# Attention with one decay product of 512 columns per bank, and the square of the results after the next tile's first two exponentials

## What was changed

The right factor of the decay product keeps its 16 heads side by side. The left factor becomes one matrix for the four heads of a bank: each head's three part rows get rows of their own (4 x 3 instead of 3), and the right mask holds ones only where row and head belong together. So a bank is one product with a moving operand of 512 columns. The mask of spare rows begins at row 113 instead of 122. The left parts are loaded by three transfers instead of one. ScalarE's order within a step changes as the last hunk shows.

```diff
-SPARE = P - 6
+PARTS = 3
+ONE_ROW = PARTS + 4 * PARTS
+SPARE = P - ONE_ROW
...
-            def mask(rows, out, steps):
...
+            def mask_left():
+                c.link(nc.gpsimd.memset(maskl[:, :], 0.0))
+                select(maskl[:, :], ALU.not_equal, MASKED, 1 - ONE_ROW, 1, [[-1, P]])
+                select(maskl[:, SPARE + 1:P], ALU.is_ge, MASKED, P - 2, -1, [[0, P - SPARE - 1]])
+                select(maskl[:, :], ALU.is_ge, 1.0, -ONE_ROW, 1, [[0, P]])
+                mask(0)
+
+            def mask_right():
+                c.link(nc.gpsimd.memset(maskr[:, :, :], 0.0))
+                select(maskr[:, :, :], ALU.is_gt, 1.0, ONE_ROW, -1, [[0, 4], [1, P]])
+                select(maskr[:, :, :], ALU.is_ge, 0.0, -ONE_ROW, 1, [[0, 4], [0, P]])
+                for q in range(PARTS):
+                    select(maskr[:, :, :], ALU.not_equal, 1.0, -PARTS - 4 * q, 1, [[-1, 4], [0, P]])
+                mask(1)
...
-    sp.dma_start(g.aml[c][3:6, :, :], d.am[0][:, bass.ds(b, 1), :, c * P:(c + 1) * P].rearrange(
-        "q b h t -> q (b h) t")).then_inc(g.am_in[c], 16)
-    sp.dma_start(g.amr[c][0:3, :, :], d.am[1][:, bass.ds(b, 1), :, c * P:(c + 1) * P].rearrange(
+    for q in range(PARTS):
+        at = PARTS + 4 * q
+        sp.dma_start(g.aml[c][at:at + 4, :, :], d.am[0, q, b, :, c * P:(c + 1) * P].rearrange(
+            "(a k) t -> a k t", k=4)).then_inc(g.am_in[c], 16)
+    sp.dma_start(g.amr[c][0:PARTS, :, :], d.am[1][:, bass.ds(b, 1), :, c * P:(c + 1) * P].rearrange(
...
-                for gg in range(4):
-                    h = 4 * gg + k
-                    nc.tensor.matmul(out[:, gg * P:(gg + 1) * P], aml[c][:, h, :], amr[c][:, h, :],
-                                     start=(gg == 0), stop=False, skip_group_check=True)
+                nc.tensor.matmul(out[:, :].rearrange("p (a t) -> p a t", t=P), aml[c][:, k, :],
+                                 amr[c][:, :, :].rearrange("p (a k) t -> p k a t", k=4)[:, k, :, :],
+                                 start=True, stop=False, skip_group_check=True)
...
-                if r >= 1:
-                    square(i, r - 1)
                 if not is_last:
                     exps(r + 1, 0, use(next2(r)), bank(r, next2(r)))
                     exps(r + 1, 1, use(next2(r) + 1), bank(r, next2(r) + 1))
+                if r >= 1:
+                    square(i, r - 1)
...
-                g.aml.append(c.sb(f"aml{k}", [P, NH, P], BF16))
+                g.aml.append(c.sb(f"aml{k}", [P, 4, P], BF16))
+                c.sb(f"aml_beside{k}", [P, 12, P], BF16)
```

More of the change, by code:

```diff
@@ L162, in front_stage @@
         later_in = a.sem("g_later_in")
-        maskl, maskr = [a.sb("gmask" + n, [P, P], BF16) for n in "lr"]
+        maskl, maskr = a.sb("gmaskl", [P, P], BF16), a.sb("gmaskr", [P, 4, P], BF16)
         pool_chain, masks_ready, tanh_ready = map(a.sem, ("gt_pool", "gt_masks_ready", "gt_tanh"))
@@ L167, in front_stage, with decay_masks @@
         turned_to = [x[:, S:S + P] for x in (psF[0], psF[1], psG[0])]
+        def decay_masks(g, c):
+            return ((g.aml[c][:, :, :], maskl[:, :].rearrange("p (o t) -> p o t", o=1).broadcast_to([P, 4, P])),
+                    (g.amr[c][:, :, :].rearrange("p (a k) t -> p a k t", k=4),
+                     maskr[:, :, :].rearrange("p a (o t) -> p a o t", o=1).broadcast_to([P, 4, 4, P])))
         def second_set(eng, copy):
@@ L173, in second_set @@
             eng.wait_ge(masks_ready, 2)
-            for out, rows in ((g.aml[1], maskl), (g.amr[1], maskr)):
-                copy(out[:, :, :], rows[:, :].rearrange("p (o t) -> p o t", o=1).broadcast_to([P, NH, P]))
+            for out, rows in decay_masks(g, 1):
+                copy(out, rows)
         def run(step, drain):
@@ L296, in _, with select, mask @@
             c = Chain(pool, pool_chain)
-            def mask(rows, out, steps):
[L302 to L307, removed]
+            def select(rows, compare, fill, base, sign, pattern):
+                c.link(nc.gpsimd.affine_select(out=rows, in_=rows, compare_op=compare, fill=fill, base=base,
+                                               pattern=pattern, channel_multiplier=sign))
+            def mask(n):
+                out, rows = decay_masks(g, 0)[n]
+                nc.gpsimd.tensor_copy(out, rows).then_inc(masks_ready, 1)
+            def mask_left():
[11 more added lines that the diff above has]
+                mask(1)
             def step(p):
@@ L315, in step @@
                 if p == 2:
-                    mask(maskl, g.aml[0], ((ALU.not_equal, MASKED, -5, 1, [[-1, P]], 0),
-                                           (ALU.is_ge, MASKED, P - 2, -1, [[0, P - SPARE - 1]], SPARE + 1)))
+                    mask_left()
                 if p == 3:
-                    mask(maskr, g.amr[0], ((ALU.is_gt, 1.0, 6, -1, [[1, P]], 0),))
+                    mask_right()
             run(step, lambda p: None)
@@ L530, in gates_saved @@
         yield
+LOADS = PARTS + 1
 def load_decay(sp, g, d, b, c):
-    sp.dma_start(g.aml[c][3:6, :, :], d.am[0][:, bass.ds(b, 1), :, c * P:(c + 1) * P].rearrange(
-        "q b h t -> q (b h) t")).then_inc(g.am_in[c], 16)
-    sp.dma_start(g.amr[c][0:3, :, :], d.am[1][:, bass.ds(b, 1), :, c * P:(c + 1) * P].rearrange(
+    for q in range(PARTS):
[3 more added lines that the diff above has]
+    sp.dma_start(g.amr[c][0:PARTS, :, :], d.am[1][:, bass.ds(b, 1), :, c * P:(c + 1) * P].rearrange(
         "q b h t -> q (b h) t")).then_inc(g.am_in[c], 16)
@@ L712, in decay @@
                 if k == 0:
-                    pe.wait_ge(am_in[c], 64 * i + 32 * (r // 2 + 1))
-                for gg in range(4):
-                    h = 4 * gg + k
-                    nc.tensor.matmul(out[:, gg * P:(gg + 1) * P], aml[c][:, h, :], amr[c][:, h, :],
-                                     start=(gg == 0), stop=False, skip_group_check=True)
+                    pe.wait_ge(am_in[c], 16 * LOADS * (2 * i + r // 2 + 1))
+                nc.tensor.matmul(out[:, :].rearrange("p (a t) -> p a t", t=P), aml[c][:, k, :],
+                                 amr[c][:, :, :].rearrange("p (a k) t -> p k a t", k=4)[:, k, :, :],
+                                 start=True, stop=False, skip_group_check=True)
                 lo = P - 32
```

## The program it belongs to

```python
log_fg = jnp.where(ltr, fg_mat[:, :, 1:, 1:], -jnp.inf)
log_D = log_fg + jnp.transpose(ig, (0, 1, 3, 2))
max_log_D = jnp.max(log_D, axis=-1, keepdims=True)
D = jnp.exp(log_D - max_log_D)
qk = jnp.einsum('bhsd,bhtd->bhst', qh, kh) / jnp.sqrt(jnp.asarray(dh, q.dtype))
C = qk * D
normalizer = jnp.maximum(jnp.abs(C.sum(-1, keepdims=True)), jnp.exp(-max_log_D))
Cn = C / (normalizer + EPS)
h = jnp.einsum('bhst,bhtd->bhsd', Cn, vh)
...
x = x + jnp.tanh(g_xattn[0]) * _L0_xattn_ref(_layernorm(x, axis=-1), ctx_2048, ctx_2048, ...)
x = x + jnp.tanh(g_ffn[0]) * _L0_ffn_ref(_layernorm(x, axis=-1), ...)
```

## Where the time went without the edit

| what | before |
|---|---|
| time, median of 3 runs | 768.2 us (764.73 to 770.99) |
| span of the profiled execution | 765.4 us |
| PE, DVE, ACT, POOL busy over the span | 90%, 67%, 53%, 51% |
| 200 to 250 us: PE, DVE, ACT, POOL busy, of 50 us | 44.05, 38.41, 31.52, 40.69 |
| L716 decay products, 512 of them | 51.7 us busy |
| L820 exponentials, 128 of them | 596 ns each |
| L844 square, length in the stretch shown | 0.60 us |
| L901 weighings, 128 of them | 681 ns each |

### Profiler output for the unedited kernel

The page is one execution under the profiler, slowest core; times in us unless marked ns, Lnnn a source line. Parts: engine busy times, 40 slices in busy tenths (PEclk is TensorE's granted clock), DMA queues, the critical chain, the costliest instruction groups (busy, mean ns, idle before and its releaser), DMA issues.

```text
span 765.4 us, 19439 instructions
## 1 busy us (share of the span) xinstructions
PE 688.8 (90%) x7407; PEld 601.5 (79%) x7408; DVE 509.7 (67%) x1010; ACT 408.6 (53%) x848; POOL 391.6 (51%) x592
## 2 busy tenths in 40 slices
PE   0777798899899987999999999999999999999994
PEld 0554577777677766888899988999999999999992
DVE  4759578988877889764378894434666767667640
ACT  0677466676566765544453232223666566665651
POOL 2410487888888875321123352133257667576643
PEclk9999799999999999999999999999999999999996
DMA  7885555456545512777522313315588879888844
GB/s 249 285 278 192 143 176 159 134 154 197 159 140 175 174 68 111 276 274 257 192 75 91 109 56 110 97 57 177 185 240 225 243 236 232 249 228 249 235 95 55
DMA packets 90217, 134.62 MB, mean 176 GB/s; under 512 B 16704, under 2 KB 43840, under 8 KB 90144
## 3 DMA queue, kind: packets, MB, share of 16 engines
q1 hardware_dynamic: 73472, 106.04, 42.4%
q0 software_dynamic: 7168, 17.04, 11.2%
q10 hardware_dynamic: 9504, 10.55, 4.3%
HBM read 92.06 MB, written 33.95 MB: 165 GB/s over the span
## 4 chain that ended last, share of the span: by engine, by line
PE 70%; DVE 8%; ACT 4%; issue 3%; POOL 3%; DMA 1%; POOLq 0%; ACTq 0%; DVEq 0%
PE psH L1319 32%; PE psY L1339 16%; PE psQ L731 4%; PE ring L748 4%; PE psO L776 3%; PE ring L716 2%; PE ring L742 2%; ACT dec L820 2%; DVE dec L901 2%; PE psT L1299 2%; PE psR L1366 2%; ACT sq L844 1%; PE psT L1374 1%; POOL out L1842 1%; DMA out<-ystage,sidx 1%
## 5 line engine op out<-in xcount | busy, mean ns | idle before, releaser
L1319 PE MATMUL psH<-xh,w13h 128*128 128x256 f32 (+1 forms) x768 | 220.7, 287 | 0.8 <-issue 0.8
L1319 PE MATMUL psH<-xh,w13l 128*128 128x256 f32 (+1 forms) x768 | 215.4, 280 | 0.0
L1319 PE MATMUL psH<-xl,w13h 128*128 128x256 f32 (+1 forms) x768 | 215.1, 280 | 0.0
L1810 POOL TENSOR_TENSOR hl<-sg,hh 128x256 fp32r<-128x256 f32 (+1 forms) x96 | 78.7, 832 | 179.7 <-ACT hh L1442 179.2
L1319 PEld LDWEIGHTS psH<-xh,w13h 128*128 128x128 f32 (+1 forms) x768 | 138.0, 180 | 9.2 <-issue 8.3
L1319 PEld LDWEIGHTS psH<-xl,w13h 128*128 128x128 f32 (+1 forms) x768 | 138.3, 180 | 0.8
L1319 PEld LDWEIGHTS psH<-xh,w13l 128*128 128x128 f32 (+1 forms) x768 | 138.0, 180 | 0.0
L1573 DVE TENSOR_TENSOR sg<-sg,psH 128x256 f32<-128x256 f32 (+1 forms) x96 | 40.0, 416 | 97.9 <-ACT sg L1437 97.9
L1437 ACT ACTIVATE sg<-psH 128x256 f32<-128x256 f32 (+1 forms) x96 | 36.4, 379 | 128.6 <-PE psH L1319 127.9
L901 DVE SCALAR_TENSOR_TENSOR dec<-psQ,dec 128x512 f32<-128x512 f32 x128 | 79.4, 681 | 36.2 <-PE psQ L731 36.2
L820 ACT ACTIVATE dec<-ring 128x512 f32<-128x512 f32 x128 | 71.2, 596 | 19.3 <-PE ring L719 18.7
(11 more groups left out here) (229 smaller groups left out, 1398.5 us busy)
## 6 DMA issues: line engine op xcount, KB each, us to landing
raw<-w13T SPq DMA_DIRECT2D x64, 352.0 KB, 4.5
gcT<-ctxT ACTq DMA_DIRECT2D x8, 1024.0 KB, 6.0
kT<-ctxT SPq DMA_DIRECT2D x16, 512.0 KB, 4.4
ctxs<-ctx SPq DMA_DIRECT2D x16, 512.0 KB, 3.8
xn<-xnorm SPq DMA_DIRECT2D x16, 512.0 KB, 4.0
out<-xres SPq DMA_DIRECT2D x16, 512.0 KB, 4.9
raw<-w2T SPq DMA_DIRECT2D x16, 512.0 KB, 4.1
qst<-qT_all SPq DMA_DIRECT2D x14, 512.0 KB, 5.2
```

What stands on the lines that cost most here:

```text
L1319: last = nc.tensor.matmul(psH[m][0:n, v, :], w[wp][:, c, col:col + n], x[xp][:, c, :], start=(c == 0 and k == 0), stop=(c == DC - 1 and k ...
L1810: nc.gpsimd.tensor_tensor(hs[u.p][1][0:n, m, :], sg[0:n, m, :], hs[u.p][0][0:n, m, :].bitcast(F32), ALU.subtract).then_inc(hl_ready, 1)
```

## Timing with the edit

Slower: a run takes 0.84% more time than it did.

| what | before | after |
|---|---|---|
| time, median of 9 runs each | 767.31 us | 774.35 us |
| ratio, 95% interval | | 1.0084 [1.0063, 1.0105] |
| span of the profiled execution | 765.4 us | 772.2 us |
| first weighing starts | 85.62 us | 87.49 us |
| first to second weighing | 5.74 us | 7.04 us |

The kernel became slower by 0.84%, about 6.4 us by that ratio. "Weighing" is the first of a tile's four weighings; their starts are read from the trace of each kernel and split the span into stretches that can be compared.

The account below looks back on a forecast made before the run. Attention's chain round each tile, TensorE nearly full beside it, was taken to decide about 90 to 290 us. About 2.7 us gained over 31 tiles, masks under 1 us either way, made 3 us less: 765 us, range 757 to 771.

Parts of the forecast that it names:

- the product and the reordering: Attention tiles: one decay product per bank and an earlier value product together save 0.45 us per tile at best.
- a late square that takes back most: ScalarE's square ends about 1.1 us later, leaving a gain of 0.09 us per tile on average.
- The mechanism of the state product: Odd tiles: VectorE's take frees the accumulator at about 215.95 instead of 214.83; the state product would be ready near 215.2.
- One product of 512 columns, 0.16 us less per bank: Decay bank between values and queries: one product estimated at 0.24 us replaces four taking 0.40 us.
- The value product 0.3 us earlier in every tile: After VectorE's weighings: ScalarE's exponential no longer stands behind the square, freeing the value product 0.3 us earlier.
- Odd steps 0.2 us slower, even ones 0.37 faster: Attention tiles: steps with a state product lose 0.2 us, others gain 0.37; about 2.7 us gained for 31 tiles.
- Gate work hides the late square, statistics give it back: VectorE: tiles with gate work give a little more gain; those with statistics of the next stage give it back.
- The front stage under 1 us: Front stage: the masks are worth under 1 us either way.
- VectorE as the limit in every tile: VectorE, idle about 1 us per tile before its take, limits every tile: 0.25 us each, 776 us; slower-by-over-1% chance 0.11.

## Review

### Why the prediction was wrong

The prediction was 765 us, range 757 to 771, with the product and the reordering worth up to 0.45 us a tile and a late square that takes back most. Measured were 774.35 us, outside the range and on the other side.

**The main cause** is the late square. ScalarE squares a tile's results, and only then may VectorE read them out of the accumulator; that reading is called the take here. On every odd step but the first, TensorE's state product must wait until VectorE has taken the results of tile r-2. In the changed kernel these waits are 7.1 us in all, in the kernel before 1.9. With the square put back alone the kernel took 767.93 us, ratio 1.0018; with only the square moved, in the old kernel, 770.59 us, ratio 1.0057. The square late on even steps alone, the ones whose take the state product needs, gave 773.2 us, ratio 1.0080, with 7.2 us of waits; late on odd steps alone it gave 768.81 us, 1.0017 and 1.8 us.

The late take costs in two ways. Eight odd steps, in which the first weighing still waits for the queries, became 0.2 to 0.5 us longer each by the state product, 3.3 us in all. In four more, those into tiles 15, 17, 29 and 31 (counted from 0), VectorE has work for the next stage behind the take and no idle time before the next weighings, so the late take reaches them directly: these steps became 0.4 to 1.1 us longer, 3.5 us in all. The other steps gave 2.2 us back, 1.2 of them in the steps into tiles 19 and 30.

The mechanism of the state product stood in the prediction: it had the accumulator freed about 1.1 us later, and measured were 1.1 in the stretch shown and 1.0 in plain tiles. That this number fits is partly luck. It had the square 1.1 us later and the take right behind it; the square came 1.3 us later, and in the kernel before the take had stood 0.29 us behind it, because it followed VectorE's own weighings. What failed were the gains set against it, the size of the loss on odd steps, the steps in which VectorE has other work, and one cost that was passed over.

**One product of 512 columns, 0.16 us less per bank: measured 0.** The prediction set the 0.40 us that four products span against 0.24 us for the one, which is twice the 120 ns by which a row of 512 columns is longer than one of 256; the row of 512 columns itself was 400 ns long. So the one side held the fixed part of a product's length and the other did not, and that part overlaps with the next product: rows of 128 columns were 225 ns long on average, but only 56 ns apart. The four products of 128 columns stood 56 ns apart, start to start (median of 354 pairs in the trace before), and the corner came 152 ns after the last: 320 ns. The one product stands 322 ns ahead of the corner. The Trainium skill, "TensorE: Matmul & The Clock Gate", section "Back-to-back issue gap", has N/2.4 + 2.5 ns between isolated products; an estimate by it is 56 ns for 128 columns and 216 for 512. The same section gives about 81 and 131 ns for products that each follow a weight load in a stream, as these do. The traces agree with the first, 56 ns and at most 225, and not with the second, and the measurement decides. By the estimate four products cost 8 ns more than one. Nearly all of the rest of the 322 ns is the change from 128 rows to 32: with the corner over 128 rows the distance fell to 225 ns. "TensorEngine Tiling (Array Packing)", section "Key Properties", of the Trainium skill says that changing the tiling mode drains the engine; the 97 ns that went with the change of rows are in line with it. The corner itself grew from 24 to 60 columns and costs 18 ns more before the next product.

**The value product 0.3 us earlier in every tile: measured 0 in most, 0.13 in six.** The moved square was to let the value product start sooner after the weighings. The gain was read from one tile, in which the value product started 0.34 us after the weighings. In 23 of the first 31 tiles of the trace before, that distance was under 0.2 us, mostly 0.10, and there is nothing to gain: the weighings end last. In the six tiles around the one read, the distance fell from about 0.35 to about 0.23.

**Odd steps 0.2 us slower, even ones 0.37 faster.** With both leads gone, steps without gate or statistics work went from 5.75 to 6.24 us (odd) and from 6.32 to 6.29 (even). In the six tiles just named odd steps lost 0.2 to 0.3 us, and even ones went from 6.48 to 6.35. In the tile that the prediction read the loss was 0.33 us: the state product starts 0.15 us after the take has freed the accumulator, which the 0.2 us do not hold. In plain tiles it had started 4.04 us after the weighings, not 4.28, so the same late take cost 0.5 us there.

**Gate work hides the late square, statistics give it back: measured 0.9 and 1.7 us more.** VectorE makes gates and, for the next stage, statistics beside some of the tiles. Of the odd steps with gate work only the two in which the state product had waited before, by 1.27 and 0.61 us, stayed nearly as they were (7.08 to 7.03 us, 6.41 to 6.40). The other three lost 0.5 us each. From tile 4 to 14, where the gate work lies, 63.35 us became 64.28; from 14 to 19, where the statistics lie, 32.17 became 33.90, above all by the two steps without spare time on VectorE. From the second weighing to the last all steps together make 4.6 us more.

**The front stage under 1 us: measured 1.3 to 1.4 in the traces.** The prediction looked at the masks and passed over the transfers. Three loads of four partitions each replace one load, and SyncE issues them in turn. The end of the front stage in the kernel before (timeline, as above):

```profile
78.50 0.30 SPq L536 DMA_DIRECT2D aml<-am  x1
78.84 0.25 SPq L538 DMA_DIRECT2D amr<-am  x1
...
80.69 0.61 PE L716 MATMUL ring<-amr,aml 128*128 128x128 bf16 x4 [2.66 <-DMA amr<-am]
```

and with the new product alone, the square in its old place:

```profile
79.09 2.07 SPq L563 DMA_DIRECT2D aml<-am  x3
...
81.21 0.45 SPq L565 DMA_DIRECT2D amr<-am  x1
...
83.28 0.61 PE L741 MATMUL ring<-amr,aml 128*128 128x512 bf16 x1 [5.65 <-DMA amr<-am]
```

The three left loads take 2.07 us to issue and the right one 0.45, against 0.30 and 0.25. From the first issue to the first product it is 4.19 us instead of 2.19, and to the first weighing 8.52 instead of 7.12 (8.44 in the changed kernel). The first weighing itself starts at 87.61 instead of 85.62 us, but 0.6 of these 2.0 us lie ahead of the loads and are not theirs: with only the square moved, and the old loads, it starts at 86.62 us, again 7.12 after the first issue. Later loads are hidden behind a tile's work. By the times the whole product part costs 0.18%, 1.4 us, with an interval that reaches down to none.

So the sum is: 0.66% or 5.1 us for the late square (ratio 1.0084 over 1.0018), and about 1.4 us for the product's loads. The profiled execution of the changed kernel also shows 1.3 us more between its first two weighings, 7.04 instead of 5.74. That isn't laid to the change: its granted clock was still at the lower of the two levels (1.2 and 2.4 GHz) for part of this stretch, 0.61 on average from 90 to 94 us, and 1.00 in the kernel before. The square has no part in it, since the first one starts at 97.30 us, behind the second weighing at 94.53, and the kernel with the new product alone had 5.75 us. Over all seven profiled executions, three had 1.00 from 90 to 94 us and 5.65 to 5.75 us between the weighings, four had 0.50 to 0.66 and 7.04 to 7.97 us. Why the clock rose later in those four is open.

The rival named in the prediction, VectorE as the limit in every tile, had nearly the right price (776 us) for a reason that is wrong as it stands. The square late on odd steps left VectorE waiting 9.9 us for it, and the kernel ran no longer than with the square put back (1.0017 and 1.0018). Of the steps that became longer, VectorE was the limit only in the four named above.

A form in which VectorE takes the results beside ScalarE's square was not tried. Both read the same PSUM buffer. The Trainium skill, "PSUM — Partial Sum Buffer", section "PSUM bank collisions raise a hardware error", says that two engines may not be at one bank in the same partitions at once. No run here shows it.

### What to carry to other kernels

Before an operation is moved behind others on its engine, follow who is released by it, step by step, until you reach the engine that sets the time, and check each kind of step. Here the square released VectorE's take, and the take released TensorE's state product one step later, on every second step only. Look also for the steps in which the engine in between has no idle time: there the delay reaches the next tile without TensorE. Price short matrix products by the distance between starts, not by their length, and look for changes in the number of rows around them. To price a change in the front, measure from the event that it changes, not from the start of the execution. Read a gap in several tiles before multiplying it by their number.

### What the runs showed that was not expected

A change between 128 and 32 rows in consecutive products cost about 100 ns each time: 322 ns fell to 225 when the corner took 128 rows, and the next change, from corner to queries, rose from 1 to 124 ns. From 32-row corner to 32-row queries, which lie in other rows, the two started 1 ns apart. So it matters where the change of rows stands: with the corner over 128 rows the profiled execution took 186.87 us from the second weighing to the last instead of 189.06, though the measured times (766.38 and 767.93 us, ratios 0.9994 and 1.0018 with overlapping intervals) do not prove the gain. A load of four partitions with four pieces of 256 bytes each kept SyncE 0.61 us in the median, while the one load of three partitions with 16 such pieces, which it replaced, kept it 0.24 us. The median of the right factor's load, whose source and shape are unchanged, rose from 0.30 to 0.45 us behind them; why is open.
